# A two-layer graph convolution on one core: shared steps of 128 in the build, three first positions run together, and another order of sums at the start and at the change of layers

### What does this kernel compute?

```python
def _ngcf_conv(x, W1, W2, src, dst, n_nodes):
    ones = jnp.ones(src.shape[0], dtype=x.dtype)
    deg_out = jnp.clip(jax.ops.segment_sum(ones, src, num_segments=n_nodes), 1.0)
    deg_in = jnp.clip(jax.ops.segment_sum(ones, dst, num_segments=n_nodes), 1.0)
    norm = jax.lax.rsqrt(deg_out[src] * deg_in[dst])
    h_src = x[src]
    h_dst = x[dst]
    msg = (h_src @ W1 + h_src * h_dst @ W2) * norm[:, None]
    agg = jax.ops.segment_sum(msg, dst, num_segments=n_nodes)
    return x @ W1 + agg

# x (6250, 64) fp32; src, dst (200000,) int32, sorted by dst
h = jnp.maximum(_layernorm(x, axis=-1), 0.0)
h = _ngcf_conv(h, W1_1, W2_1, src, dst, n)
h = jax.nn.relu(h)
h = _ngcf_conv(h, W1_2, W2_2, src, dst, n)
x = x + h
```

### What does the change do?

`SPAN`, the edges read for a group, goes from 384 to 320. The 320 edges of a group are laid out in three steps of 128 by reading the middle 64 twice; of the middle step only the half that belongs to the row's parity is kept (`halves`), and two neighbouring groups then share one one-hot of the middle step: 40 steps of comparison for a block in place of 48. `products` still makes 48 matmuls for a block. The out-degrees of the last block are added straight from PSUM by VectorE, and GpSimd leaves its part of `hist` out. Three tiles are unpacked within the build (after blocks 30, 34 and 38). The features are scaled in eight pieces, the first two of 3 and 4 blocks, and the first three positions take each piece in turn. The accumulators are three banks (four at the start) and there are three homes for tiles (five at the start) in place of two. The turns and weighings of positions 0 to 5 and 49 to 52 have places of their own, and the last matmul of position 49 is made after the 26th of position 50. The core of the diff:

```diff
 TILES, ROWS = 7, 112
 PER_TILE = BLOCKS // TILES
-SPAN = 384
-STEPS = SPAN // 128
+
+
+SPAN = 320
+WIDE = 384
+STEPS = WIDE // 128
 BSTEPS = WORDS * STEPS
+LSTEPS = WORDS * 5 // 2
+ULOWS = LSTEPS // 2
 GRAIN = 16
 ROWLEN = 1600
...
 UPT = 2 * PER_TILE
-KEYLEN = GROUPS * STEPS * 2
-STACKLEN = 2 * PER_TILE * SPAN
+KEYLEN = BLOCKS * LSTEPS * 2
+STACKLEN = 2 * PER_TILE * WIDE
 MID = 24
...
+    fine_wide = [[bass.AP(fine[t].tensor, fine[t].offset + k * SPAN, [fine[t].ap[0], [128, 2], [1, 192]])
+                  for k in range(2)] for t in range(TILES)]
+    q_wide, place_wide, p_wide = (a.rearrange("p (a e) -> p a e", a=2) for a in (q_i, place, p_rows[:]))
+
+    shared = rows[:, 0, 128:256].rearrange("p (a e) -> p a e", a=2)
+    own = halves[:].unsqueeze(2).to_broadcast([ROWS, 2, 64])
     work_f = work[:].bitcast(FP32)
     s_hi = [work_f[:, i * D:(i + 1) * D] for i in range(2)]
...
+    acc = [diff[0][:, 0], diff[0][:, 1], iota_bank]
     turn_z = [diff[1][:, i] for i in range(2)]
...
@@ -319,6 +333,27 @@
     APPLY = 51
 
     NORM = {APPLY + 3 * i: (i % 2, i // 2) for i in range(2 * (BLOCKS // PIECE))}
+
+
+
+    PIECES = ((0, 3), (3, 7), (7, 14), (14, 21), (21, 28), (28, 35), (35, 42), (42, 49))
+    TOGETHER = 3
+    SAVE_BESIDE = {3: UNITS - 2, 5: UNITS - 1}
+    UNPACK_BESIDE = {30: 0, 34: 1, 38: 2}
+
+    def home(n):
+
+        return n if n < 2 else (3, 4, 2)[n % 3]
+
+    TURNS = {3: {20: 0, 32: 1}, 4: {18: 2}, 5: {8: 3, 44: 4}, 6: {30: 5},
+             BLOCKS + 1: {}, BLOCKS + 2: {6: BLOCKS, 40: BLOCKS + 1}, BLOCKS + 3: {30: BLOCKS + 2}}
+    WEIGHS = {3: {44: 0}, 4: {8: 1, 40: 2}, 5: {24: 3}, 6: {10: 4, 45: 5},
+              BLOCKS + 1: {}, BLOCKS + 2: {18: BLOCKS}, BLOCKS + 3: {6: BLOCKS + 1, 45: BLOCKS + 2}}
+
+    AHEAD = 26
+
+    def bank(n):
+        return slab[1] if n == TOGETHER else acc[n % 3]
 
     STORES = ((0, 16), (16, 32), (32, 42), (42, 48), (48, 49))
...
@@ -604,19 +647,19 @@
             def weigh(t):
                 dve.wait_ge(place_ready, t - 1)
                 dve.wait_ge(turned, t)
-                nc.vector.scalar_tensor_tensor(p_rows[:], q_i, -128.0, fine[t][:, 0], ALU.mult, ALU.add).then_inc(p_saved, 1)
+                nc.vector.scalar_tensor_tensor(p_wide, q_wide, -128.0, fine_wide[t][0], ALU.mult, ALU.add).then_inc(p_saved, 1)
                 dve.wait_ge(rows_out, 16 * t)
-                nc.vector.scalar_tensor_tensor(rows[:, 0].bitcast(U16), place, 8 * 2048.0, place, ALU.is_le,
-                                               ALU.mult).then_inc(exact_ready, 1)
+                v(nc.vector.scalar_tensor_tensor(rows[:, 0].bitcast(U16), place, 8 * 2048.0, place, ALU.is_le, ALU.mult))
+                nc.vector.tensor_tensor(out=shared, in0=shared, in1=own, op=ALU.mult).then_inc(exact_ready, 1)
...
             def low_hots(b):
-                steps = slice(b * BSTEPS, (b + 1) * BSTEPS)
+                steps = slice(b * LSTEPS, (b + 1) * LSTEPS)
                 dve.wait_ge(keys_ready, b // PER_TILE + 1)
                 if b >= LOS_RING:
                     dve.wait_ge(slab_ready, 2 * (b - LOS_RING + 1))
-                key = keys[:, steps, :].unsqueeze(2).to_broadcast([128, BSTEPS, 64, 2])
+                key = keys[:, steps, :].unsqueeze(2).to_broadcast([128, LSTEPS, 64, 2])
                 val = (iota_ps.rearrange("e (v t) -> e v t", t=2).unsqueeze(1)
-                       .to_broadcast([128, BSTEPS, 64, 2]))
+                       .to_broadcast([128, LSTEPS, 64, 2]))
                 nc.vector.tensor_tensor(out=los[:, b % LOS_RING].rearrange("e s (v t) -> e s v t", t=2),
                                         in0=key, in1=val, op=ALU.is_equal).then_inc(los_ready, 1)
...
             def unpack(n, fields=range(4)):
-                if n >= 2:
-                    dve.wait_ge(acc_ready, n - 1)
+                if n >= 5:
+                    dve.wait_ge(acc_ready, n - 2)
+                if n < BLOCKS:
+                    dve.wait_ge(words_copied, n + 1)
                 packed = words[:, n % BLOCKS].rearrange("p q w -> p (q w)").bitcast(I32).rearrange(
                     "p (q w) -> p q w", w=WORDS // 2)
                 for s in fields:
-                    to = tile_words[:, n % 2, :, 8 * s:8 * s + 8]
+                    to = tile_words[home(n)][:, :, 8 * s:8 * s + 8]
                     if s == 0:
                         ins = nc.vector.tensor_scalar(to, packed, 0x03030303, None, ALU.bitwise_and)
                     else:
...
+                if b in UNPACK_BESIDE:
+                    unpack(UNPACK_BESIDE[b])
                 if b == STD_BESIDE:
                     dve.wait_ge(std_ready, 1)
                     nc.vector.reciprocal(rstd[:], std[:]).then_inc(rstd_ready, 1)
-            dve.wait_ge(words_copied, 2)
-            dve.wait_ge(los_ready, BLOCKS)
-            dve.wait_ge(diff_ready, UNITS * STEPS // 2)
-            unpack(0)
-            unpack(1)
-            dve.wait_ge(hist_added, BLOCKS + 1)
-            v(nc.vector.tensor_tensor(out=degrees[:], in0=hist[:, 0], in1=hist[:, 1], op=ALU.add))
-            nc.vector.tensor_scalar(rdo[:], degrees[:], 1.0, None, ALU.max).then_inc(deg_ready, 1)
+            dve.wait_ge(hist_added, BLOCKS)
+            nc.vector.tensor_tensor(out=rdo[:], in0=hist[:, 0], in1=hist[:, 1], op=ALU.add).then_inc(deg_summed, 1)
+            dve.wait_ge(deg_summed, 1)
+            dve.wait_ge(slab_ready, UNITS - 1)
+            nc.vector.tensor_tensor(out=degrees, in0=rdo[:], in1=slab[0][:, 0:Q - 1], op=ALU.add).then_inc(deg_summed, 1)
+            dve.wait_ge(deg_summed, 2)
+            dve.wait_ge(slab_ready, UNITS)
+            nc.vector.tensor_tensor(out=degrees, in0=degrees, in1=slab[1][:, 0:Q - 1], op=ALU.add).then_inc(deg_summed, 1)
+            dve.wait_ge(deg_summed, 3)
+            nc.vector.tensor_scalar(rdo[:], degrees, 1.0, None, ALU.max).then_inc(deg_ready, 1)
             nc.vector.memset(parts0[:, :, 128:129], 1.0 / UNIT)
-            nc.vector.tensor_reduce(out=totals[:, 0:1], in_=degrees[:], axis=AX.X, op=ALU.add)
             dve.wait_ge(deg_rooted, 1)
-            nc.vector.reciprocal(rdo[:], rdo[:]).then_inc(rdo_kept, 1)
-            dve.wait_ge(rdo_kept, 1)
-            v(nc.vector.tensor_scalar(rdo_sc0[:], rdo[:], SC0, None, ALU.mult))
+            nc.vector.reciprocal(rdo_sc0[:], rdo[:]).then_inc(rdo_ready, 1)
+            dve.wait_ge(rdo_ready, 1)
             dve.wait_ge(normed, BLOCKS // PIECE)
+
             def scaled_piece(i):
-                qs = slice(i * PIECE, (i + 1) * PIECE)
-                nc.vector.scalar_tensor_tensor(scaled[:, qs], h[:, qs], 0.0,
-                                               rdo_sc0[:, qs].unsqueeze(2).to_broadcast([128, PIECE, D]),
-                                               ALU.max, ALU.mult).then_inc(scaled_ready, 1)
+                qs = slice(*PIECES[i])
+                nc.vector.tensor_tensor(out=scaled[:, qs], in0=h[:, qs],
+                                        in1=rdo_sc0[:, qs].unsqueeze(2).to_broadcast([128, qs.stop - qs.start, D]),
+                                        op=ALU.mult).then_inc(scaled_ready, 1)
 
             def low_piece(i):
-                qs = slice(i * PIECE, (i + 1) * PIECE)
+                qs = slice(*PIECES[i])
                 dve.wait_ge(hi0_ready, i + 1)
-                nc.vector.tensor_tensor(out=parts0[:, qs, D:2 * D], in0=scaled[:, qs], in1=parts0[:, qs, 0:D],
-                                        op=ALU.subtract).then_inc(parts0_ready, 1)
-
-            PIECES = BLOCKS // PIECE
+                nc.vector.scalar_tensor_tensor(parts0[:, qs, D:2 * D], scaled[:, qs], 0.0, parts0[:, qs, 0:D],
+                                               ALU.max, ALU.subtract).then_inc(parts0_ready, 1)
+
             scaled_piece(0)
-            for i in range(1, PIECES):
+            for i in range(1, len(PIECES)):
                 scaled_piece(i)
                 low_piece(i - 1)
-            low_piece(PIECES - 1)
-            dve.wait_ge(words_copied, BLOCKS)
...
-            for n in range(POSITIONS + 1):
-                if n > 0:
-                    finish(n - 1)
+            dve.wait_ge(los_ready, BLOCKS)
+            dve.wait_ge(diff_ready, UNITS * STEPS // 2)
+            unpack(3)
+            sums(0)
+            sums(1)
+            unpack(4, (0, 1))
+            low_turned(0)
+            unpack(4, (2, 3))
+            low_turned(1)
+            sums(2)
+            finish(0)
+            finish(1)
+            unpack(5, (0, 1))
+            low_turned(2)
+            unpack(5, (2, 3))
+            sums(3)
+            finish(2)
+            nc.vector.tensor_reduce(out=totals[:, 0:1], in_=degrees, axis=AX.X, op=ALU.add)
+            unpack(6)
+            low_turned(3)
+            for n in range(TOGETHER + 1, POSITIONS + 1):
+                finish(n - 1)
                 if n == BLOCKS:
                     dve.wait_ge(root_ready, BLOCKS)
```

(161 more changed lines are left out.)

73 lines of the change are left out of this document (30 added, 43 removed).

### What did one profiled run look like?

The page is one execution under the profiler, slowest core; times in us unless marked ns, Lnnn a source line. Parts: engine busy times, 40 slices in busy tenths (PEclk is TensorE's granted clock), DMA queues, the critical chain, the costliest instruction groups (busy, mean ns, idle before and its releaser), DMA issues.

```text
span 527.0 us, 19705 instructions
## 1 busy us (share of the span) xinstructions
PE 486.6 (92%) x7949; PEld 454.9 (86%) x7949; DVE 423.9 (80%) x1026; ACT 250.3 (47%) x704; POOL 219.5 (42%) x425
## 2 busy tenths in 40 slices
PE   2799798889999994999999999998999999999995
PEld 2578686778788883999999999998999999999995
DVE  6999999999999999677777777776666666666663
ACT  0299698899999993333333333332212111121211
POOL 3356677598998873233333333333100100001000
PEclk9899899999999997899999999999999999999999
DMA  3329202010201000000000000000000020020011
GB/s 66 95 64 119 67 2 67 3 47 22 69 1 42 2 2 1 2 2 3 4 3 3 2 2 3 4 2 3 2 2 2 5 39 3 2 39 5 2 29 19
DMA packets 18135, 11.29 MB, mean 21 GB/s; under 512 B 14144, under 2 KB 16720, under 8 KB 18045
## 3 DMA queue, kind: packets, MB, share of 16 engines
q1 hardware_dynamic: 17117, 7.60, 7.7%
q0 software_dynamic: 896, 2.41, 1.7%
q10 hardware_dynamic: 32, 0.01, 0.0%
HBM read 6.61 MB, written 3.33 MB: 19 GB/s over the span
## 4 chain that ended last, share of the span: by engine, by line
PE 62%; DVE 18%; issue 16%; POOL 2%; DMA 1%; ACT 1%; SPq 0%; DVEq 0%; POOLq 0%
PE diff L906 52%; DVE los L620 11%; PE slab L827 3%; PE diff L891 2%; DVE stats L628 1%; DMA los<-in_dst_dram 1%; PE slab L869 1%; PE diff L812 1%; PE turn_t L869 1%; PE diff L887 1%; DVE mixed L659 1%; DVE los L705 1%; DVE los L698 1%; POOL words L426 1%; PE diff L787 0%
## 5 line engine op out<-in xcount | busy, mean ns | idle before, releaser
L906 PE MATMUL diff<-los,mixed 128*128 128x129 f16 x2401 | 156.0, 223 | 6.9 <-DVE los L705 6.3
L620 DVE TENSOR_TENSOR los<-mixed,iota_bank 128x6144 bf16<-128x6144 bf16 x49 | 161.3, 3341 | 0.0
L906 PEld LDWEIGHTS diff<-los,mixed 128*128 128x128 fp8e4 x2401 | 146.8, 99 | 10.0 <-issue 6.4
L906 PE MATMUL diff<-late,mixed 128*128 128x128 f16 x2401 | 150.7, 219 | 3.1 <-POOL late L525 3.1
L906 PEld LDWEIGHTS diff<-late,mixed 128*128 128x128 fp8e4 x2401 | 145.4, 99 | 4.1 <-issue 2.5
L827 PEld LDWEIGHTS slab<-hots,los 128*128 128x128 bf16 x2352 | 121.0, 99 | 20.8 <-ACT saved L944 4.8
L827 PE MATMUL slab<-hots,los 128*128 128x98 fp8e5 x2352 | 127.7, 211 | 5.4 <-DVE los L620 5.2
L514 POOL TENSOR_TENSOR work<-work,h 128x64 f32<-128x64 f32 x98 | 31.3, 319 | 229.6 <-DVE work L726 229.6
L935 ACT ACTIVATE hots<-diff 128x784 f16<-128x784 f32 x147 | 118.9, 852 | 10.9 <-PE diff L812 10.7
L659 DVE TENSOR_SCALAR mixed<-words 128x400 int32<-128x400 int32 x294 | 96.1, 367 | 0.0
L426 POOL TENSOR_SCALAR words<-saved 128x784 uint16<-128x784 uint16 x49 | 77.7, 1586 | 0.4
(11 more groups left out here) (137 smaller groups left out, 406.0 us busy)
## 6 DMA issues: line engine op xcount, KB each, us to landing
x_sb<-in_x_dram SPq DMA_DIRECT2D x4, 384.0 KB
rows_table<-rows SPq DMA_DIRECT2D x6, 252.0 KB, 2.4
mixed<-rows_table SPq DMA_DIRECT2D x18, 84.0 KB, 3.0
out_dram<-x_sb SPq DMA_DIRECT2D x8, 128.0 KB
los<-in_dst_dram SPq DMA_DIRECT2D x1, 750.0 KB
out_dram<-x_sb SPq DMA_DIRECT2D x4, 80.0 KB
out_dram<-x_sb SPq DMA_DIRECT2D x4, 48.0 KB
rows_table<-rows SPq DMA_DIRECT2D x1, 180.0 KB, 2.4
```

The lines of the kernel that those rows point to most:

```text
L620: nc.vector.tensor_tensor(out=los[:, b % LOS_RING].rearrange("e s (v t) -> e s v t", t=2), in0=key, in1=val, op=ALU.is_equal).then_inc(los ...
L906: ins = nc.tensor.matmul(acc[a][:, 0:width], tiles[:, a, q], parts[:, q, 0:width], start=(q == 0), stop=(q == BLOCKS - 1))
```

### What were the times without the change?

| | before |
|---|---|
| time, median of 3 | 526.63 us |
| profiled execution: its own time, its span | 528.68 us, 527.0 us |
| granted TensorE clock, mean | 0.982 |
| busy: PE, DVE, ACT, POOL | 486.6, 423.9, 250.3, 219.5 us |
| L620, comparison on DVE | 49 of 3341 ns, 161.3 us |
| L827, products on PE | 2352, 127.7 us |
| L812, weighings on PE | 294, 67.0 us |
| L659 and L657, unpacking on DVE | 392 of 349 to 367 ns, 130.3 us |
| PE busy between 360 and 370 us | 6.85 us |

### What happened to the run time?

Faster: a run takes 2.0% less time than it did.

The changed kernel takes 516.31 us (median of 8 runs, 515.27 to 518.85), the kernel before 526.66 us in the same comparison (8 runs). The ratio is 0.9801, 95% interval 0.9778 to 0.9825: it is faster by 10.35 us, where about 21 us were forecast (505.5 us, 500 to 512).

A forecast was written before the change was run, and what follows sets the result against it. TensorE was taken to become the bound of the build, with VectorE nearly level before; 526.6 us less 11 (build), 6.8 (start of first layer) and 3 (change of layers) gave about 505.8, predicted as 505.5 us, range 500 to 512.

The forecast's parts named there:

- second and third term: Start of the first layer, shorter wait after the last product: 6.8 us saved; change of layers, TensorE's idle time: 3 saved.
- first term: In the build: TensorE becomes the bound, 10.6 us saved, 2 more from the rest, 1.5 taken back: 11.
- gap-free 3.24 us: In the build: one block costs TensorE 54 matmuls, 48 products and 6 weighings, run without a gap in 3.24 us.
- the shorter comparison moves the bound to TensorE: In the build: comparison of a block falls from 3.34 to about 2.8 us on VectorE; all 54 matmuls stay.
- A costlier saving of the keys: In the build: together with new stalls on ScalarE, takes 1.5 us of the gain back.
- new stalls on ScalarE: In the build: ScalarE, 122.4 us busy, stalls; with the costlier saving of the keys, 1.5 us lost.
- upside: Behind the build: the shorter wait may avoid the clock of 0.57 between 210 and 215 us; not in the sum.
- turnings owed and a backlog of VectorE: Start of the first layer: three turnings owed and a wait for VectorE's backlog add 2 us to the third position's end.
- The strongest way to a slower kernel: Build keeps its pace, key saving delays it, VectorE's three-position backlog stalls TensorE: 529 us; slower at 0.025.

### Why was the prediction right or wrong?

It foretold 505.5 us (500 to 512) with 0.96 for faster, as three terms: 11 us from a build bound by TensorE, 6.8 from the start of the first layer, 3 from the change of layers. Measured were 526.66 to 516.31 us, 10.35. The direction held. The second and third term came nearly as forecast, 6.0 and 3.5 us in the traces. The first term failed: 1.6 us in place of 11.

**The main cause.** The build ended only 1.6 us earlier (last product at 200.67 and 199.04 us). The step that failed is the one that adds three unpackings of 1.4 us to VectorE and then takes TensorE's own work as the length of the build: it put at nothing what an unpacking does to TensorE. In the build GpSimd is busy 80% of the time, and there an unpacking instruction (0.36 us alone) took up to 1.74 us. The third unpacking took 4.6 us, behind the first two (4.3 and 1.8 us) and 2.6 us of other work, and the three buffers of finished comparisons ran empty. TensorE stood 2.9 us, and the clock was then granted at 0.50 for 6.8 us. The build had been 6.7 us ahead before this block and was 1.0 us ahead two blocks on.

With this one unpacking made behind the build the kernel took 512.50 us, 14.5 under the kernel before in place of 10.35. With GpSimd told to wait for it, the same unpacking in the same place took 2.4 us, TensorE waited 0.6 and the kernel was 13.6 us under the kernel before by the ratio. With the twelve instructions spread over twelve blocks the long wait was gone as well, at 13.4 us under it. With TensorE kept running on 50 needless matmuls in the stall, the clock stayed at 1.0 and the loss fell from 5.6 to 3.0 us in the traces: some 2.7 us are the clock. The time of that run, 515.68 us, does not show this clear of noise.

The Trainium skill, "SBUF — State Buffer", section "SBUF: two separate sides", says that VectorE and GpSimd share a pair of ports under an exclusive lock: of a VectorE instruction in a two-port mode and a GpSimd instruction, the one that starts first holds the pair for its whole length, and the other is blocked. The trace agrees for the unpackings: they end 0.25 us after a GpSimd instruction does. In which mode they ran no row shows. The comparisons, with two inputs, one of them in PSUM, kept their 2.81 us beside the same GpSimd work.

**The rest of the first term.** The third unpacking is 5.6 us in the traces, 4.2 by the times, of the 9.4 us that the first term lacks. With all three unpackings made behind the build the kernel still took 512.02 us, and its build ended 8.7 us earlier and not 11: so even without the stall the time stands over 6 us above the forecast. Two readings of the forecast were too good. It took a block at its gap-free 3.24 us, but with no unpacking in the build blocks 9 to 46 still took 3.38 us each (62.84 to 187.86 us), with waits of up to 0.6 us for ScalarE's weights among them. And it took the pace before as one mean over 60 to 195 us. Block by block, the kernel before had lost its time early: 6.5 us for the step from block 8 to 9, with a wait of 2.07 us for a comparison and half clock behind it, and 3.95 us a block from 9 to 21. From 21 to 46 it already took 3.32, and so does the changed kernel without unpackings.

**What bounds the build.** That the shorter comparison moves the bound to TensorE was right only in part. Between 65 and 112 us VectorE is still busy for 46.9 of 47 us with no unpacking in the build, TensorE for 44.8. Between 112 and 187 us it is 70.0 of 75 us for VectorE, 73.8 for TensorE and 72.7 for ScalarE. With 8 of 40 steps compared twice, 33.2 us more for VectorE, the kernel took 538.17 us, 11.2 more than the kernel before and 21.5 more than the change; so the shorter comparison is what carries this build with its unpackings.

**The head.** "A costlier saving of the keys" was counted, with new stalls on ScalarE, at 1.5 us. In the traces the changed kernel is 1.6 us behind at block 0. The first rows leave 0.33 us later (18.91 in place of 18.58), TensorE's first weighing starts at 22.35 in place of 21.08, behind a DMA, and half clock lasts 6.8 us in place of 3.4. A part of it is the clock of one execution. Over the six other traces of changed kernels the half clock of the head lasted 3.4 to 10.2 us and block 0 was 1.2 to 2.8 us behind. With 10.2 us of it block 8 was 2.9 us behind or more, with 6.8 us 1.7 or 1.8. In the one trace with 3.4 us, as long as before, block 8 was still 1.3 us behind, and that much the clock does not explain. Which part of the change costs it no run shows.

**Behind the build.** 6.8 us were forecast for the start of the first layer; the third position ended 13.6 us after the last product in place of 19.6, which is 6.0. The wait for the first piece was 3.15 us and not 2.3; a part of that, about 0.5 us by the rows, is a sum of counts, 0.2 us of work, that took 1.53 beside a GpSimd instruction and held up the next sum. The 147 matmuls of three positions, put at 8.5 us, took 10.4, the first of them at half clock: the clock fell here too, for 3.4 us in place of 10.2, so what had been counted as upside only came in part. The 2 us set aside for turnings owed and a backlog of VectorE were too many: by the end of position 6 the lead had shrunk by 0.9 us, 0.2 of it a wait for VectorE, and at position 48 it was whole again.

**The change of layers.** 3 forecast, 3.5 measured; no wait is left.

**The strongest way to a slower kernel** was TensorE and ScalarE holding the old pace. Between blocks 9 and 46 the pace improved from 3.52 us a block to 3.38 in the kernel with no unpacking in the build; in the changed kernel, with its stall, it was 3.56. What the prediction lacked was a way in between, where an engine with slack in sum stalls the others once.

### What carries over to other kernels?

Slack in sum does not pay for a burst: hold the added work, in one piece and at the durations it has beside the other engines, against the number of ready buffers at that place. Take durations of VectorE instructions from a stretch where GpSimd is as busy as it will be; here 0.36 us became up to 1.74. A stall of TensorE is to be priced with the half clock behind it: a wait of 2.9 us cost 5.6. And read the slack block by block before pricing it from a mean: here a faster comparison gained 4.0 us in one step and 5.3 in the next twelve blocks, and nothing in the 25 after them.

### What did the runs show of the hardware?

The same `tensor_scalar` on int32 (128x400) took 0.36 us with GpSimd standing and up to 1.74 us beside it, ending about 0.25 us after the GpSimd instruction; comparisons of 2.81 us were not stretched. One wait of 2.9 us in an otherwise busy TensorE was followed by a clock of half for 6.8 us, one of 2.07 us in the kernel before by 3.4 us, and 50 matmuls of 128 columns (2.96 us), put in the wait of 2.9, kept it at full. The Trainium skill, "TensorE: Matmul & The Clock Gate", section "HAM oscillation — how this bites in real kernels", tells of waits, there for a DMA, that bring the half clock; the trace agrees for a wait on VectorE, with 24 products in 2.15 us behind the wait and in 1.29 with the filler.
